# Expert tiles paired and written out; unused rows scattered behind the results

### Which function is being tuned?

```python
x = x + _L0_attn_ref(_layernorm(x), ...)        # 16 states, 256 inner channels
x = x + _L0_ffn_ref(_layernorm(x), ...)

def _expert_stack(x, W1, b1, W2, b2):
    h = gelu(einsum('btd,edf->ebtf', x, W1) + b1[:, None, None, :])
    return einsum('ebtf,efd->ebtd', h, W2) + b2[:, None, None, :]

shared_enc = _expert_stack(x, sW1, sb1, sW2, sb2).sum(0)          # one expert, 512 hidden
weights = softmax(x @ gW + gb)                                    # 15 experts
topv, topi = top_k(weights, 3)
gated = (one_hot(topi, 15) * topv[..., None]).sum(axis=-2)
router_out = _expert_stack(x, rW1, rb1, rW2, rb2)                 # 15 experts, 256 hidden
router_enc = einsum('ebtd,bte->btd', router_out, gated)
return shared_enc + router_enc + x
```

### What was edited?

All 206 tiles are written out on every engine, and the loop is gone. TensorE works on pairs: two transposes four tiles ahead, two up products two tiles ahead, two down products. ScalarE turns rows four tiles ahead instead of three, VectorE copies weights five ahead instead of three. The result scatter has no bounds check; `dy` is longer by 29 x 128 rows, and each unused row carries a place of its own there. These places come in as a constant, `zt`, loaded with the others in place of two memsets, and the stores of the spare tiles move from the start to just ahead of the stores of the regions' tails.

```diff
@@ -35,9 +35,10 @@
 XW_ = P + 1
 UN = 16
 WN = 8
-NT = -(-(TOK * TOPK // P + NX) // UN) * UN
+NT = TOK * TOPK // P + NX - 1
 SPARE = NT - TOK * TOPK // P
-SKIP = 30000
+DUMP = TOK * TOPK
+NZ = NX + SPARE
 QD = 4
 QB = 512
 NQ = TOK // QB
@@ -80,15 +81,10 @@
     return slice(at, at + 1) if isinstance(at, int) else bass.ds(at, 1)
 
 
-def every(eng, prologue, step, count, un):
+def every(prologue, step, count, un):
 
     prologue()
-    for c in range(un):
-        step(Tile(0, c, un), 0)
-    with eng.Fori(0, (count - 2 * un) // un) as i:
-        for c in range(un, 2 * un):
-            step(Tile(i, c, un), 0)
-    for c in range(count - un, count):
+    for c in range(count):
         step(Tile(0, c, un), count - c)
 
 
@@ -126,7 +122,7 @@
 
         ident = sb("ident", [P, P]); GK = sb("GK", [P, NB, TOPK, C])
         TROW = sb("TROW", [1, NT], I32); TEXP = sb("TEXP", [1, NT], I32); TTAIL = sb("TTAIL", [1, NE], I32)
-        zt = sb("zt", [P, XW_]); sb2 = sb("sb2", [P, P])
+        zt = sb("zt", [P, P + NZ], U32); sb2 = sb("sb2", [P, P])
         stack[0] = first
 
         XL = [sb(f"XL{k}", [P, C, P]) for k in range(2)]
@@ -190,11 +186,11 @@
         dx1 = nc.dram_tensor("dx1", [NB, P, C, P], FP32)
         dxn = nc.dram_tensor("dxn", [NB, P, C, P], FP32)
         dslot = nc.dram_tensor("dslot", [NX * REG + SPARE * P, XW_], FP32)
-        dy = nc.dram_tensor("dy", [TOPK * TOK, P], FP32)
+        dy = nc.dram_tensor("dy", [DUMP + NZ * P, P], FP32)
 
         d_st, d_x1, d_z, d_tail = sem("d_stored"), sem("d_x1_stored"), sem("d_spare"), sem("d_tails")
         d_sc = [sem(f"d_dispatched{k}") for k in range(2)]; d_xn = [sem(f"d_xn_stored{k}") for k in range(2)]
-        v_tab, v_zt = sem("dve_tables"), sem("dve_zt")
+        v_tab = sem("dve_tables")
         v_cq, v_cs = sem("dve_combine_chain"), sem("dve_sum_chain")
         v_first, p_first, a_first = sem("dve_first_part"), sem("pe_first_part"), sem("act_first_part")
         d_e, d_sw = sem("d_expert_weights"), sem("d_shared_weights"); d_xs = [sem(f"d_rows{k}") for k in range(UN)]; d_ys = [sem(f"d_result{k}") for k in range(WN)]
@@ -217,6 +213,10 @@
         ov = out.rearrange("b (t p) e -> b p t e", p=P)
 
 
+        def unused_rows(k):
+
+            return zt[:, k:k + XW_].bitcast(FP32)
+
         def t_slot(j):
             o = j.c % 2 * 512
             return WD[0][:, o:o + P]
...
@@ -317,9 +317,6 @@
                 sp.dma_start(AQ[q.c % QD][:], dx1[b, :, c * 4:c * 4 + 4]).then_inc(d_aq[q.c % QD], 16)
                 sp.dma_start(BQ[q.c % QD][:], dxn[b, :, c * 4:c * 4 + 4]).then_inc(d_aq[q.c % QD], 16)
 
-            sp.wait_ge(v_zt, 1)
-            for k in range(SPARE):
-                sp.dma_start(dslot[NX * REG + k * P:NX * REG + (k + 1) * P], zt[:]).then_inc(d_z, 16)
             residual(0)
             for s in STEPS:
                 if has(s + 4):
@@ -334,12 +331,14 @@
             expert_weights()
             shared_start()
 
+            for k in range(SPARE):
+                sp.dma_start(dslot[NX * REG + k * P:NX * REG + (k + 1) * P], unused_rows(NX + k)).then_inc(d_z, 16)
             for c in range(QD, NQE):
                 shared_in(Tile(0, c, QD))
             sp.wait_ge(v_tab, 1)
             for e in range(NX):
                 at = sp.value_load(TTAIL[0:1, e:e + 1], min_val=0, max_val=NX * REG - P)
-                sp.dma_start(dslot[bass.ds(at, P)], zt[:]).then_inc(d_tail, 16)
+                sp.dma_start(dslot[bass.ds(at, P)], unused_rows(e)).then_inc(d_tail, 16)
             sp.wait_ge(v_tab, 2)
             sp.wait_ge(d_x1, 16 * NB)
             for k in range(2):
@@ -362,7 +361,7 @@
                 wait(sp, d_ys[j.c % WN], j.prior(WN, 16, -16))
                 sp.dma_start(XS[j.c % UN][:], dslot[bass.ds(at, P)]).then_inc(d_xs[j.c % UN], 16)
 
-            every(sp, lambda: None, lambda j, left: rows(j), NT, UN)
+            every(lambda: None, lambda j, left: rows(j), NT, UN)
 
             def results_in(q):
 
...
@@ -415,14 +414,13 @@
 
             def result(j):
                 g.wait_ge(v_y, j.at(1, 1))
-                g.indirect_dma_start(dy.ap(), bass.IndirectOffsetOnAxis(ap=XS[j.c % UN][:, P:].bitcast(U32), axis=0), YT[j.c % WN][:], None,
-                                     bounds_check=TOPK * TOK - 1, oob_is_err=False).then_inc(d_ys[j.c % WN], 16)
+                g.indirect_dma_start(dy.ap(), bass.IndirectOffsetOnAxis(ap=XS[j.c % UN][:, P:].bitcast(U32), axis=0), YT[j.c % WN][:], None).then_inc(d_ys[j.c % WN], 16)
 
             for c in range(NT):
                 result(Tile(0, c, UN))
 
             for k in range(WN):
-                g.wait_ge(d_ys[k], 16 * (NT // WN))
+                g.wait_ge(d_ys[k], 16 * len(range(k, NT, WN)))
 
         @block.scalar
         def _(a):
@@ -655,14 +653,14 @@
                 for h in range(FH):
                     x = a.activation(HT[j.c % 4][:, h], h_slot(j, h), ACT.Gelu, bias=WS[j.c % WN][:, F + h:F + h + 1])
                 x.then_inc(a_g, 1)
-                if not left or left > 3:
-                    turned(j.next(3))
+                if left > 4:
+                    turned(j.next(4))
 
             def first_tiles():
-                for c in range(3):
+                for c in range(4):
                     turned(Tile(0, c, UN))
 
-            every(a, first_tiles, hidden, NT, UN)
+            every(first_tiles, hidden, NT, UN)
 
             shared(Tile(0, NQE, QD))
             for c in range(NQE, NQ):
@@ -887,13 +885,10 @@
                 wait(v, d_sc[m % 2], ROWS * (m // 2))
                 v.tensor_copy(PU[m % 2][:], PF[:]).then_inc(v_pos, 1)
 
-            v.memset(zt[:], 0.0).then_inc(v_k, 1)
-            v.wait_ge(v_k, 1)
-            v.memset(zt[:, P:].bitcast(U32), SKIP).then_inc(v_zt, 1)
             v.memset(W[:], 0.0).then_inc(v_k, 1)
             v.memset(PA[:], 0.0).then_inc(v_k, 1)
             v.memset(SK[:], 1.0).then_inc(v_k, 1)
-            v.wait_ge(v_k, 4)
+            v.wait_ge(v_k, 3)
             v.memset(SK[:, :, 0], 0.0).then_inc(v_k, 1)
             v.memset(KX[0][:], 0.0).then_inc(v_k, 1)
             v.memset(KX[1][:], 0.0).then_inc(v_k, 1)
...
@@ -1014,15 +1009,15 @@
                 v.tensor_tensor(YT[j.c % WN][:], o_slot(j), WS[j.c % WN][:, F + FH:F + FH + P], ALU.add).then_inc(v_y, 1)
 
             def tile(j, left):
-                if not left or left > 3:
-                    take(j.next(3))
+                if left > 5:
+                    take(j.next(5))
                 give(j)
 
             def first_tiles():
-                for c in range(3):
+                for c in range(5):
                     take(Tile(0, c, UN))
 
-            every(v, first_tiles, tile, NT, UN)
+            every(first_tiles, tile, NT, UN)
 
             def combine(q):
 
...
@@ -1308,21 +1303,27 @@
                     x = t.matmul(o_slot(j), HT[j.c % 4][:, h], WS[j.c % WN][:, F + FH + P + h * P:F + FH + P + (h + 1) * P], start=(h == 0), stop=(h == FH - 1))
                 x.then_inc(p_2, 1)
 
-            def tile(j, left):
-                if not left or left > 3:
-                    turn(j.next(3))
-                if not left or left > 2:
-                    up(j.next(2))
-                down(j)
+            def pair(i):
+                a, b = Tile(0, 2 * i, UN), Tile(0, 2 * i + 1, UN)
+                if a.c + 4 < NT:
+                    turn(a.next(4))
+                    turn(b.next(4))
+                if a.c + 2 < NT:
+                    up(a.next(2))
+                    up(b.next(2))
+                down(a)
+                down(b)
 
             def first_tiles():
-                for c in range(3):
+                for c in range(4):
                     turn(Tile(0, c, UN))
                 for c in range(2):
                     up(Tile(0, c, UN))
 
             t.wait_ge(v_pos, NB)
-            every(t, first_tiles, tile, NT, UN)
+            first_tiles()
+            for i in range(NT // 2):
+                pair(i)
 
             t.wait_ge(v_y, NT)
             s_up(Tile(0, NQE, QD))
@@ -1362,6 +1363,7 @@
         "w_bcd": two(w_bcd), "bdt": np.broadcast_to(g["b_dt"], (128, 16)), "alog": np.broadcast_to(g["A_log"], (128, 16)),
         "gw": np.concatenate([g["f_gW"], np.zeros((128, 1), f32)], 1),
         "gb": np.broadcast_to(np.concatenate([g["f_gb"], np.full(1, -1e30, f32)]), (128, NE)),
+        "zt": np.concatenate([np.zeros((128, 128), np.uint32), (DUMP + np.arange(NZ)[None, :] * P + idx[:, None]).astype(np.uint32)], 1),
         "sb2": np.broadcast_to(g["f_sb2"], (128, 128)), "iota": np.broadcast_to(np.arange(NE, dtype=f32), (128, NE)),
         "idc": (np.arange(TOPK)[None, :, None] * TOK + np.arange(C)[None, None, :] * P + idx[:, None, None]).astype(f32),
         "ereg": np.broadcast_to(np.arange(NE, dtype=f32) * REG, (128, NE)), "tri": (idx[:, None] < idx[None, :]).astype(f32),
...
```

(10 more changed lines are left out.)

### What does the profiler show before the change?

One profiled execution on the slowest core, in us unless ns is written; L12 is line 12 of the kernel. 1 busy time (PEld: TensorE's weight loads), 2 busy tenths in 40 slices (PEclk: granted clock), 3 DMA queues, 4 the chain that ended last, 5 costly groups with the idle time before them and its releaser, 6 DMA issues.

```text
span 826.8 us, 18074 instructions
## 1 busy us (share of the span) xinstructions
PE 692.0 (84%) x4624; PEld 554.7 (67%) x4624; DVE 567.9 (69%) x1791; ACT 494.7 (60%) x1225; POOL 406.1 (49%) x404
## 2 busy tenths in 40 slices
PE   0689989898989999763498988898988898999990
PEld 0358777777777778562276877777777777767770
DVE  4566989898988888753906555555555555537998
ACT  2788777787877686613342565655555555664430
POOL 0000007373737374776760677777767777750000
PEclk9999999999999999986699999999999999999995
DMA  7310123332323232317645333333323333359992
GB/s 184 86 52 27 52 81 102 103 103 79 103 81 101 79 103 81 128 46 260 222 117 176 91 94 97 97 95 95 92 85 98 100 99 97 119 177 318 321 304 69
DMA packets 118845, 99.49 MB, mean 120 GB/s; under 512 B 14942, under 2 KB 103651, under 8 KB 118658
## 3 DMA queue, kind: packets, MB, share of 16 engines
q1 hardware_dynamic: 105986, 73.49, 30.4%
q0 software_dynamic: 12800, 25.30, 8.8%
HBM read 54.64 MB, written 45.14 MB: 121 GB/s over the span
## 4 chain that ended last, share of the span: by engine, by line
PE 60%; DVE 14%; issue 9%; ACT 8%; DMA 5%; POOL 2%; SPq 1%; DVEq 1%; ACTq 0%; POOLq 0%
PE PMW L1308 9%; PE WD L1300 6%; DVE OQ L1040 5%; PE WD L1084 5%; PE PA L1300 4%; PE PMW L1181 4%; PE SM L1094 3%; PE SM L1300 3%; PE PMW L1157 3%; PE PA L1221 3%; PE SM L1134 3%; ACT XN L485 2%; PE WD L1292 2%; PE WD L1213 2%; DMA XQB<-dx2t 2%
## 5 line engine op out<-in xcount | busy, mean ns | idle before, releaser
L411 POOL DMA_INDIRECT dslot<-XW,PU x192 | 194.1, 1011 | 236.0 <-DVE PU L888 179.9
L418 POOL DMA_INDIRECT dy<-YT,XS x208 | 211.7, 1018 | 97.0 <-issue 52.1
L1008 DVE COPY WS<-WE 128x642 f32 x208 | 104.9, 504 | 115.4 <-issue 111.5
L1308 PE MATMUL PMW<-WS,HT 128*128 128x128 f32 x832 | 127.6, 276 | 0.0
L649 ACT ACTIVATE XTT<-WD 128x128 f32<-128x128 f32 x208 | 57.6, 278 | 113.1 <-PE WD L1292 113.1
L1308 PEld LDWEIGHTS PMW<-WS,HT 128*128 128x128 f32 x832 | 110.4, 193 | 0.2 <-ACT HT L656 0.2
L1300 PE MATMUL WD<-XTT,WS 128*128 128x128 f32 x416 | 71.1, 295 | 14.1 <-issue 5.8
L1300 PEld LDWEIGHTS WD<-XTT,WS 128*128 128x128 f32 x416 | 55.1, 193 | 31.6 <-issue 25.2
L1014 DVE TENSOR_TENSOR YT<-PMW,WS 128x128 f32<-128x128 f32 x208 | 59.8, 288 | 13.9 <-PE PMW L1308 8.6
L656 ACT ACTIVATE HT<-WD,WS 128x128 f32<-128x128 f32 x208 | 64.6, 365 | 5.2 <-PE WD L1300 3.2
L733 DVE SCALAR_TENSOR_TENSOR CA<-WD,conv_w,CA 128x1023 f32<-128x1023 f32 (+2 forms) x48 | 61.3, 1280 | 8.0 <-ACT CA L447 6.6
(11 more groups left out here) (171 smaller groups left out, 1418.4 us busy)
## 6 DMA issues: line engine op xcount, KB each, us to landing
XS<-dslot SPq DMA_DIRECT2D x208, 64.5 KB, 1.9
YQ<-dy SPq DMA_DIRECT2D x48, 256.0 KB, 4.3
WE<-in_we_dram SPq DMA_DIRECT2D x1, 4815.0 KB, 17.6
XL<-in_x_dram SPq DMA_DIRECT2D x8, 512.0 KB, 3.8
XR<-in_x_dram SPq DMA_DIRECT2D x8, 512.0 KB, 5.1
dx<-X SPq DMA_DIRECT2D x8, 512.0 KB
dxn<-XW SPq DMA_DIRECT2D x8, 512.0 KB, 3.6
dx2t<-X2T SPq DMA_DIRECT2D x8, 512.0 KB, 3.7
```

The source lines that it names most:

```text
L411: g.indirect_dma_start(dslot.ap(), bass.IndirectOffsetOnAxis(ap=PU[m % 2][:, k, t:t + 1], axis=0), XWB[m % 2][:, k, t, :], None).then_inc( ...
L418: g.indirect_dma_start(dy.ap(), bass.IndirectOffsetOnAxis(ap=XS[j.c % UN][:, P:].bitcast(U32), axis=0), YT[j.c % WN][:], None, bounds_chec ...
L1008: v.tensor_copy(WS[j.c % WN][:], WE[:, e]).then_inc(v_ws, 1)
L1308: x = t.matmul(o_slot(j), HT[j.c % 4][:, h], WS[j.c % WN][:, F + FH + P + h * P:F + FH + P + (h + 1) * P], start=(h == 0), stop=(h == FH - 1))
```

### What were the times without the change?

| what | value |
|---|---|
| median of 3 runs | 831.99 us (830.25 to 834.27) |
| the profiled execution's own time | 828.63 us |
| its span | 826.8 us |
| PE busy | 692.0 us, 84% |
| PE weight loads busy | 554.7 us, 67% |
| VectorE busy | 567.9 us, 69% |
| ScalarE busy | 494.7 us, 60% |
| GpSimd busy | 406.1 us, 49% |
| result scatters (L418), 208 | 211.7 us, mean 1018 ns, 97.0 us idle before them |
| dispatch scatters (L411), 192 | 194.1 us, mean 1011 ns |
| weight copies (L1008), 208 | 104.9 us, mean 504 ns |

### What was expected?

The prediction took GpSimd's result scatters to become the expert stage's limit, with TensorE almost level before. It summed 832.0 - 15 (shorter stage) + 1.5 (constant and spare stores) = 818.5 us, predicting 818 us, range 808 to 827.

### Faster or slower?

New time over old: 0.9953, so close to no change.

The changed kernel takes 828.8 us (median of 19 runs, 823.94 to 833.52), the kernel before 832.0 us (19 runs, 828.38 to 838.17). The ratio is 0.9953, 95% interval 0.9938 to 0.9969: half a per cent faster, where 1.7% was forecast, and outside the range of 808 to 827 us.

What follows compares the result with a forecast made beforehand.

Steps and rivals of the forecast that it cites:

- GpSimd becomes the limit: Routed expert stage: TensorE falls to about 1.28 us a tile or a little less, leaving GpSimd's result scatters as the limit.
- a scatter then comes every 1.29 us: Expert stage: 206 tiles at 1.29 us take 265.7 us, about 458 to 724 us, 15 us less than before.
- pairing would help by hiding TensorE's short waits: TensorE in the expert stage: pairing hides most of the short waits for transposed rows; no separate size given.
- a loop boundary stops TensorE for 1.6 us: Expert stage: TensorE stands from 606.11 to 607.72 at a loop boundary; writing out removes 11 x 1.6 = 17.6 us.
- the missing bounds check is worth 0.01 to 0.02 us a scatter: GpSimd's result scatters in the expert stage: dropping the check saves perhaps 0.01 to 0.02 us each.
- constant and spare stores cost 1.5 us: Outside the stage: added constant costs about 0.5 us at the start, 14 spare stores before the tails perhaps 1 us.
- The way to the slower side: Fetching long written out streams stalls TensorE or VectorE, say 20 us against 17.6; about 836 us, chance of slower 0.06.

### Why was the prediction wrong?

**The main cause of the outcome: pairing gives back much of what writing out wins.** GpSimd's result scatters are the limit of the expert stage, and a scatter (0.96 us alone) is stretched by a VectorE weight copy that starts 0.05 to 0.35 us ahead of it or 0.35 to 0.5 us into it. With one tile after another, written out, the copies start in a steady, mostly harmless place; in pairs, with the copies five tiles ahead, more of them start where they stretch a scatter. The changed kernel takes 828.8 us; with the pairs undone, and with them the rows turned and the weights copied three tiles ahead again, it takes 821.1 us, and the mean scatter is 0.988 us instead of 1.029. With the copies cut from 642 to 130 columns and the pairs kept it takes 814.8 us, the scatters 0.960 us, one every 1.265 us. The kernel before with nothing but its loops written out takes 820.8 us. What the scatters of the stage take beyond their undisturbed length (0.96 us, or 0.97 us with the bounds check) adds up to 10 us before, 2 us with the loops alone written out, 14 us after and 6 us without the pairs. How much is due to the order in pairs and how much to the deeper copies is open: pairs with copies three ahead take 909.0 us, by another limit (each pair waits for the one before), and single tiles with copies five ahead were not run. TensorE's granted clock hardly accounts for it: it was 0.961 before and 0.942 after in the profiled executions, but the short copies took 814.8 us with 0.942 to 0.948.

**That GpSimd becomes the limit: right.** After the change it never waits more than its fixed 0.3 us, and VectorE and TensorE wait for its scatters to land.

**That a scatter then comes every 1.29 us, 265.7 us for the stage: this term failed.** It was 1.335 us and 274.5 us. The stage became 7.3 us shorter, not 15 us: nearly 8 of the 10 us by which the sum missed (818.5 forecast, 828.8 measured). The 1.29 was taken between a dense stretch of before and the undisturbed dispatch scatter, as if the scatter's own length were fixed. It is 0.96 us alone and up to 1.34 us under a copy, and the change moved the copies. The trace of before had the sign, the same instruction at 0.97 us here and 1.27 us there:

```profile
616.92 0.97 POOL L418 DMA_INDIRECT dy<-YT,XS  x1 [0.30 <-issue]
...
619.56 0.50 DVE L1008 COPY WS<-WE 128x642 f32 x1 [0.55 <-issue]
...
619.63 1.27 POOL L418 DMA_INDIRECT dy<-YT,XS  x1 [0.30 <-issue]
```

Without the pairs the interval is 1.299 us, near the forecast. The Trainium skill's page "SBUF - State Buffer", section "Who interferes with whom", says that a VectorE copy in a two-port mode holds the port pair that it shares with GpSimd for the whole instruction, and that the later one is blocked. The stretched scatters (1.28 us) and the stretched copies (0.65 us instead of 0.50) agree. That a scatter would hold the pair from its start to its end does not show: after, 27 scatters with a copy starting 0.05 to 0.35 us into them, and none just ahead, took 0.960 us on average.

**That pairing would help by hiding TensorE's short waits: wrong in effect.** After the change TensorE is not the limit, so nothing was to be had there, and the pairs gave the other engines another rhythm.

**That a loop boundary stops TensorE for 1.6 us, 17.6 us over 11 rounds: misread.** The chain of waits leaves TensorE at 606.11 and returns to it at 607.72, but in between TensorE made an up product (from 606.18), a down product (from 606.70) and a transpose (from 607.15) and stood only about 0.3 us at the end:

```profile
606.18 0.68 PE L1300 MATMUL WD<-XTT,WS 128*128 128x128 f32 x4
...
606.70 0.61 PE L1308 MATMUL PMW<-WS,HT 128*128 128x128 f32 x4
...
607.15 0.27 PE L1292 MATMUL WD<-ident,XS 128*128 128x128 f32 x1
...
607.72 0.71 PE L1300 MATMUL SM<-XTT,WS 128*128 128x128 f32 x4 [0.30 <-DVE WS L1008]
```

These are rows of the kernel before. What writing out is worth was measured by itself: the stage falls from 281.9 to 270.4 us, 4 us of it from shorter gaps between scatters and 7 us from shorter scatters. The second part was in no sum.

**That the missing bounds check is worth 0.01 to 0.02 us a scatter: right.** With the check put back the shortest scatter is 11 ns longer and the kernel takes 829.2 us, not to be told from 828.8.

**That constant and spare stores cost 1.5 us: not settled, and more than that came back outside the stage.** From the load of the expert weights to the first weight copy it takes 68.4 us before and 68.5 us with only the loops written out, but 70.6 to 70.9 us in five kernels with the moved stores, and 68.1 us in a sixth. Part of it is the wait for the shared expert's first rows, which are loaded behind the weights: it ends 20.0 and 20.2 us after the weights' load is issued in the two kernels without the moved stores, 21.3 to 22.0 us in the five, 18.6 us in the sixth. From there to the first weight copy it is 48.4 and 48.3 us against 48.9 to 49.6 us in all six. No run moved these stores alone. Nor is it settled why the part behind the stage is 1.8 us longer after (89.3 against 87.5 us); it is 89.8 us without the pairs too, and 88.5 us with only the loops written out. These two parts are also the main reason why the changed kernel without the pairs (821.1 us) is no faster than the kernel before with its loops written out (820.8 us), although it has two tiles fewer and no bounds check and its stage is 3.0 us shorter.

**The way to the slower side, long instruction streams that stall: did not happen.** With the streams written out but without the pairs, the two kernels that were run are 1.2 and 1.3% faster than before.

### What carries over to other kernels?

When an engine that issues indirect DMAs is the limit, look at the spread of its instruction's length, not at the mean: if the same scatter takes 0.96 us here and 1.28 us there, find what runs beside the long ones, and ask what the change does to its timing. A reordering that helps an engine which is not the limit can cost the one that is; time each part of a combined change alone. A chain of waits that leaves an engine does not say that the engine stood: look at its own rows for the same stretch.

### What was not expected of the hardware?

The two-source form of the copy (a tensor_tensor, 0.83 us) stretched scatters more than the plain copy (0.50 us) did: 55 scatters with such a copy starting up to 0.35 us ahead took 1.415 us on average, against 1.149 us for 64 with the plain copy, and the kernel took 842.7 us. The Trainium skill's page "SBUF - State Buffer", section "Who interferes with whom", infers that a two-source tensor_tensor leaves descriptor generation alone; for these indirect scatters the measurement differs, and it decides. The same section says that a VectorE instruction with two inputs in SBUF contends with a GpSimd instruction that reads SBUF. The scatters read their 128 places from a tile in SBUF, so this would fit, but no run here separates the reading from the rest. This form is hardly stretched itself (0.82 to 0.85 us on average wherever it starts, 0.90 us at most), whereas a plain copy that starts 0.5 to 0.6 us into a scatter takes 0.66 us on average.

And where a copy starts matters more than that it overlaps. In the changed kernel and in the one without the pairs, scatters with a single plain copy near them took 1.25 us when it started 0.05 to 0.1 us ahead, 1.09 us at 0.2 to 0.25 us ahead, 1.00 us at 0.3 to 0.35 us ahead and 0.96 us further ahead. When it started in the scatter's first 0.35 us they took 0.96 us, at 0.45 to 0.5 us 1.09 us, and later than 0.55 us again 0.96 us. Just ahead of the scatter the outcome flips: over the kernel before, the changed one, the two with written-out loops and single tiles, and the one with the check put back, a copy that started 1 to 38 ns ahead left the scatter at its 0.96 to 0.98 us and took 0.53 to 0.57 us itself, and one that started 45 to 68 ns ahead took its 0.50 us and went with a scatter of 1.26 to 1.29 us.
